# Splitting queries and keys into two float32r parts, with even and odd heads in two halves of the array

## The chip, the cores and the metric

The kernel runs on the 8 NeuronCores of one Trainium2 chip. Each core computes one of the 8 samples of the batch; nothing passes between cores. The metric is the device time of the slowest core in microseconds (us). It was 295.09 us in the median of 3 runs.

## The reference

A decoder layer with three residual blocks, each followed by a layer norm over 256 channels. Shapes are those of one core: 512 tokens, 256 channels, a context of 1601 tokens with 128 channels.

```python
x = layernorm(x + L0_attn(x))        # linear attention (elu + 1) with its own MLP of 1024 and an exact gelu
x = layernorm(x + L0_xattn(x, ctx))  # below
x = layernorm(x + L0_ffn(x))         # ternary weights, 8-bit activations, conv of 3 taps, silu

# L0_xattn: 16 heads of D = 16, scale = 1/4
q, k, v = heads(x @ Wq + bq), heads(x @ Wk + bk), heads(x @ Wv + bv)
att  = where(causal, einsum('hqd,hkd->hqk', q, k) * scale, -inf)        # 512 x 512 for each head
y    = einsum('hqk,hkd->hqd', softmax(att), v)
qc, kc, vc = heads(x @ Wcq + bcq), heads(ctx @ Wck + bck), heads(ctx @ Wcv + bcv)
attc = einsum('hqd,hkd->hqk', qc, kc) * scale                           # 512 x 1601 for each head
y    = y + einsum('hqk,hkd->hqd', softmax(attc), vc)
out  = y @ Wp + bp
```

The scores have to be close to float32, as what follows is rounded to 8 bits.

## The kernel before

**Stages.** Every engine has its own program, written out in order, with semaphores between them. TensorE computes the linear attention and its MLP first, then the projections of the context, then those of x; then comes the attention stage, which is what the change is about; the ternary feed-forward block ends the kernel.

**Halves, groups, chunks.** The 16 heads are worked on in two halves M = 0, 1 of 8 heads (`HB`). A half has four groups r: cross attention for heads 0 to 3 and 4 to 7, then self attention for the same. A group walks over tiles t of 128 keys (13 for the context, the last of 65; 4 for self), and the 4 heads of a tile make one or two *chunks* (`attention_plan`): a chunk is what one exponential reads, two banks of PSUM with up to 1024 scores per key. There are 64 chunks in a half (52 cross, 12 self); two chunks are a *turn*, so a half has 32 turns.

**Stacks.** A float32 product is made of bfloat16 products. `split_on` (lines 139 to 148) writes a tensor as three bfloat16 parts in four steps: cast, subtract, cast, subtract. Six of the nine pairs of parts are kept (`PAIRS`, line 39). DMAs on SyncE's queue (`stack`, `stack_keys`, lines 350 to 367) copy each part to its place in a *stack*: 6 x 16 = 96 rows per head for the 16 channels, and 3 more rows that add a shift (minus the row's maximum) against ones in the keys. So each head's scores for 128 keys are one matmul with 99 rows (`scores`, line 868). Context keys are stacked in `CKS`, self keys in `KS`, queries in `CQS` (one for each half) and `QS`.

**The order of work.** In a turn (loop at lines 973 to 987) TensorE issues: the scores of one chunk, the value products of the turn before (`values`, line 900: float32, 17 columns of the array for each of four heads, each head in its own 32 columns; the profile records each such matmul as two), the scores of the next chunk, then the *jobs* of the turn. The scores ring in PSUM has two places, so the scores of chunk n wait for exponential n - 2. ScalarE does nothing but exponentials here (line 599). Jobs share two banks (`B_JOB`); TensorE fills one and VectorE empties it. They are: the projections of the second half (turns -2 to 2), norms of keys and queries, a flag that says whether the cross scores are safe without a shift (`settle_flag`; they are, with this data), and in 13 or 14 turns of a half the 20 `smax` jobs: scores of 128 queries against their keys (line 934), of which VectorE masks the diagonal tile (line 1322) and takes the maxima (line 1324). Chunks of self attention get their causal mask by a matmul of 128 columns that adds it (line 871). The turns after a group's end also turn its sums over (line 908) and normalise them on VectorE; in half 1, turns 3 to 5 also project half 0 (lines 913 and 919).

**The start of the stage.** ScalarE reads each projection of half 0 with scale and bias into `F` (line 585) and VectorE splits it. SyncE copies the query stack of cross attention, waits for the flag, and then copies the self stacks. The split of the second half's context keys is done by POOL (line 469).

**The arena.** Weights of the first stages, and later the attention's buffers, lie in one carved region. SyncE's queue loads all weights at the start of the kernel, both ternary matrices among them (lines 337 and 338); VectorE takes the absolute sums of both (line 1182) and TensorE adds these over partitions (line 780) between the two halves of the MLP's first layer.

Of the kernel before, what the change touches and what calls it, by code (L numbers as in the profile page):

```python
# [7 lines left out]
BF16 = mybir.dt.bfloat16  # L8
ALU = mybir.AluOpType
ACT = mybir.ActivationFunctionType  # L10
AX = mybir.AxisListType
# [3 lines left out]
P = 128  # L15
# [27 lines left out]
SROWS = KROWS + NSPLIT  # L43

# [28 lines left out]
def attention_plan():  # L73

    groups = 2
    chunks = []
    for r in range(2 * groups):
        cross = r < groups
        for t in range(NKT if cross else NT):
            q0 = 0 if cross else t * P  # L80
            per = BANK // (S - q0)
            n = min(4, 2 * per)
            rows = P if not cross or t < NKT - 1 else LASTK
            chunks += [(r, rows, t, q0, S - q0, range(j, j + n), per) for j in range(0, 4, n)]
    return chunks
# [17 lines left out]
def self_max_plan():  # L103

    jobs = []
    for h in range(0, HB, 2):
        for g in (h, h + 1):
            jobs += [[(g, 3, 0)], [(g, 2, 0), (g, 0, 384)]]
        jobs.append([(h, 1, 0), (h + 1, 1, 256)])
    return jobs  # L110
# [28 lines left out]
def split_on(eng, src, rest, parts, done, M):  # L139

    count = M * SPLIT_STEPS
    eng.tensor_copy(parts[:, 0, :], src).then_inc(done, 1)
    eng.wait_ge(done, count + 1)
    eng.tensor_tensor(rest, src, parts[:, 0, :], ALU.subtract).then_inc(done, 1)
    eng.wait_ge(done, count + 2)
    eng.tensor_copy(parts[:, 1, :], rest).then_inc(done, 1)
    eng.wait_ge(done, count + 3)
    eng.tensor_tensor(parts[:, 2, :], rest, parts[:, 1, :], ALU.subtract).then_inc(done, 1)


def in_chunk(buf, rows, at, w, tiles, per):

    nb = -(-tiles // per)
    return buf[0:rows, at:at + nb * BANK].rearrange("p (b n) -> p b n", b=nb)[:, :, 0:per * w]


def build(nc, x, ctxT, qkvT, projT, fc1T, fc2T, wB, wpT, w1T, w2T, vec, rows, const, fill, out):
    with ExitStack() as ctx:
# [7 lines left out]
        HBS, BV = sb("HBS", [P, NHALF, 2]), sb("BV", [P, KC])  # L166
# [4 lines left out]
        CKF, CKSPL = sb("CKF", [P, SC]), sb("CKSPL", [P, NSPLIT, SC], BF16)  # L171
        CKS, KS = sb("CKS", [P, HB, SC], BF16), sb("KS", [P, HB, S], BF16)
# [15 lines left out]
        ARENA_WORDS = 23 * 1024 + 64  # L188
# [22 lines left out]
        QKVW, PW, F1W, F2W = carve([KC, 3 * C]), carve([KC, C]), carve([KC, HID]), carve([HT, C])  # L211
        W = [carve([KC, HID]), carve([HT, C])]
        X, XB, XF, X1 = (carve([NT, C]) for _ in range(4))
# [7 lines left out]
        WS, SW, ONES = sb("WS", [P, 2]), sb("SW", [P, 2]), sb("ONES", [P, P])  # L221
        RDEN = sb("RDEN", [P, NT, KC, HB])
# [7 lines left out]
        QS, CQS = carve([HB, S], BF16), [carve([HB, S], BF16) for _ in range(NHALF)]  # L230
        F = {n: [carve([S]) for _ in range(NHALF)] for n in ("q", "k", "cq")}
        SPL = {n: carve([NSPLIT, S], BF16) for n in ("q", "k", "cq")} | {"ck": CKSPL}
# [3 lines left out]
        NM, NMR, CNM, CNMR = (carve([P])[0:HB * NT] for _ in range(4))  # L236
        NMS = carve([NSPLIT, P], BF16)[0:HB * NT]
        CNMS = [carve([NSPLIT, P], BF16)[0:HB * NT] for _ in range(NHALF)]
        REC = [carve([NT, RH]) for _ in range(2)]
        stack_of = lambda n, M: {"q": QS, "k": KS, "cq": CQS[M], "ck": CKS}[n]  # L240
# [8 lines left out]
        SQT = [carve([HT, P], BF16) for _ in range(2)]  # L249
# [5 lines left out]

        def x_affine(name, M):

# [1248 lines left out]
```

## Time and profile before

| | |
|---|---|
| median of 3 runs | 295.09 us |
| profiled execution | 294.5 us |
| its slowest core, first to last instruction | 292.3 us |
| the eight cores | 290.4 to 292.3 us |
| TensorE busy | 256.8 us (88%) |
| ScalarE busy | 179.3 us (61%) |
| VectorE busy | 166.6 us (57%) |
| POOL busy | 35.9 us (12%) |
| mean granted TensorE clock, all cores | 0.955 to 0.964 |
| linear attention, its MLP, context and x projections | 0 to about 89 us |
| attention stage, first to last exponential | 89.7 to 238.4 us |
| ternary feed-forward block | 238.4 to 292.3 us |

A busy TensorE counts from the first record to the modelled end of the last, so it says that work was under way, not that the array was full. Engine PEld is TensorE's weight load. An idle engine costs time only where it is the one that the chain of waits runs through.

### The profile page before, as it was taken

What the parts mean: (1) busy time and instruction counts of PE and PEld (TensorE: products, weight loads), DVE (VectorE), ACT (ScalarE), POOL (GpSimd) and SP (SyncE); (2) the same over time, 40 slices, a digit from 0 to 9 for tenths busy, and PEclk for the clock granted to TensorE, in tenths of its full rate; (3) what the DMA queues carried; (4) which work ended last, traced back from release to release, by engine and by line L of the source; (5) the groups of instructions that cost most, each with busy time, mean ns of one, the idle gap of its engine ahead of it and who ended that gap; (6) DMA issues with size and microseconds to landing.
All of it is one profiled execution on the core that took longest, in us unless ns stands there. A gap on an engine that the chain in (4) does not pass through costs nothing.

```text
span 292.3 us, 4107 instructions; the slowest of 8 cores (290.4 to 292.3 us)
## 1 busy us (share of the span) xinstructions
PE 256.8 (88%) x1536; PEld 128.4 (44%) x1536; DVE 166.6 (57%) x391; ACT 179.3 (61%) x219; POOL 35.9 (12%) x48
## 2 busy tenths in 40 slices
PE   0799979999997999999999899999999985299482
PEld 0677758887652422332224324223322443245361
DVE  4047699933279838687501222577740136779696
ACT  2232366512556588878887687888799770337471
POOL 2330040001300029000000000000000000710012
PEclk9999989999999999999999999999999997579788
DMA  6999304900035600160026250000000000000002
GB/s 165 310 341 295 122 0 94 242 10 1 0 109 150 178 2 1 43 129 0 0 47 127 76 147 2 0 0 3 0 0 6 0 3 0 0 0 0 0 2 73
DMA packets 13424, 19.56 MB, mean 67 GB/s; under 512 B 1740, under 2 KB 10444, under 8 KB 13388
## 3 DMA queue, kind: packets, MB, share of 16 engines
q1 hardware_dynamic: 13400, 19.25, 24.1%
q8 instruction: 14, 0.23, 0.3%
q14 instruction: 10, 0.08, 0.1%
HBM read 9.03 MB, written 0.52 MB: 33 GB/s over the span
## 4 chain that ended last, share of the span: by engine, by line
PE 69%; DVE 14%; issue 5%; ACT 5%; DMA 3%; SPq 2%; POOL 1%; POOLq 0%; DVEq 0%; ACTq 0%
PE ps L868 19%; PE ps L900 19%; PE ps L688 8%; PE ps L767 5%; PE ps L934 3%; DMA ARENA<-in_qkvT 3%; SPq L322 2%; ACT ARENA L599 2%; DVE ARENA L1410 2%; PE ps L804 2%; DVE ARENA L1104 2%; PE ps L710 2%; PE ps L1051 1%; PE ps L919 1%; DVE ST L1095 1%
## 5 line engine op out<-in xcount | busy, mean ns | idle before, releaser
L599 ACT ACTIVATE ARENA<-ps 128x1024 f32<-128x1024 f32 (+3 forms) x128 | 121.8, 995 | 28.8 <-PE ps L868 23.4
L868 PE MATMUL ps<-ARENA,CKS 99*128 99x512 bf16 (+1 forms) x208 | 61.3, 383 | 3.8 <-DMA ARENA<-ARENA 1.5
L900 PE MATMUL ps<-ARENA,CVS 128*17 128x512 f32 (+1 forms) x416 | 54.7, 598 | 0.0
L868 PEld LDWEIGHTS ps<-ARENA,CKS 99*128 99x128 bf16 (+1 forms) x208 | 15.0, 99 | 56.3 <-ACT ARENA L599 40.9
L429 POOL TENSOR_TENSOR RS<-VE,HALFP 128x2 f32<-128x2 f32 (+1 forms) x12 | 8.8, 733 | 191.3 <-DVE VE L1099 191.3
L1324 DVE TENSOR_REDUCE ARENA<-ps 128x1 f32<-128x512 f32 (+3 forms) x64 | 29.2, 487 | 1.4
L688 PE MATMUL ps<-ARENA 128*128 128x256 f32 x112 | 26.5, 398 | 1.1 <-DMA ARENA<-in_qkvT 1.1
L688 PEld LDWEIGHTS ps<-ARENA 128*128 128x128 f32 x112 | 22.3, 201 | 4.9 <-DMA ARENA<-in_qkvT 1.5
L1322 DVE TENSOR_TENSOR ps<-ps,CON 128x128 f32<-128x128 f32 x64 | 16.5, 292 | 12.7 <-PE ps L934 12.7
L1270 DVE COPY ARENA<-ps 128x512 f32<-128x512 f32 x8 | 5.5, 690 | 25.9 <-PE ps L900 25.9
L900 PEld LDWEIGHTS ps<-ARENA,CVS 128*17 128x17 f32 (+1 forms) x416 | 6.9, 95 | 21.2 <-issue 19.5
L767 PE MATMUL ps<-ARENA 128*128 128x256 f32 x64 | 15.9, 412 | 0.0
L868 PE MATMUL ps<-ARENA,KS 99*128 99x512 bf16 (+3 forms) x64 | 14.6, 302 | 0.1
L767 PEld LDWEIGHTS ps<-ARENA 128*128 128x128 f32 x64 | 13.2, 208 | 2.1
L934 PE MATMUL ps<-KS,ARENA 96*128 96x512 bf16 (+3 forms) x64 | 13.3, 299 | 0.2 <-DVE ARENA L1324 0.2
L871 PE MATMUL ps<-MTB,IDB 128*128 128x128 bf16 x64 | 12.1, 220 | 0.0
L671 PE MATMUL ps<-CON,ARENA 128*128 128x128 f32 x16 | 3.6, 364 | 9.5 <-DMA CON<-in_const 7.7
L868 PEld LDWEIGHTS ps<-ARENA,KS 99*128 99x128 bf16 x64 | 6.1, 97 | 12.2 <-ACT ARENA L599 6.2
L804 PE MATMUL ps<-XT,WX 128*128 128x512 f32 x24 | 11.3, 600 | 0.2 <-ACT XT L575 0.2
L900 PE MATMUL ps<-ARENA,VS 128*17 128x512 f32 (+3 forms) x128 | 10.8, 436 | 0.0
L1276 DVE RECIPROCAL ARENA<-ps 128x16 f32<-128x16 f32 x8 | 2.1, 258 | 15.0 <-PE ps L908 15.0
L556 ACT ACTIVATE ARENA<-ps,VEC 128x256 f32<-128x256 f32 x16 | 6.7, 471 | 6.1 <-PE ps L767 6.1
(159 smaller groups left out, 341.3 us busy)
## 6 DMA issues: line engine op xcount, KB each, us to landing
CKS<-CKSPL SPq DMA_DIRECT2D x24, 200.1 KB, 4.2
ARENA<-ARENA SPq DMA_DIRECT2D x24, 128.0 KB, 2.5
KS<-ARENA SPq DMA_DIRECT2D x12, 128.0 KB, 2.4
ARENA<-in_fc1T SPq DMA_DIRECT2D x1, 1024.0 KB, 11.8
ARENA<-in_fc2T SPq DMA_DIRECT2D x1, 1024.0 KB, 15.1
ARENA<-in_w1T SPq DMA_DIRECT2D x1, 1024.0 KB, 16.7
ARENA<-in_w2T SPq DMA_DIRECT2D x1, 1024.0 KB, 15.4
WX<-in_wB SPq DMA_DIRECT2D x2, 512.0 KB, 13.3
```

The lines of the kernel that those rows point to most:

```text
L429: pool.tensor_tensor(RS[n][:, cols], VE[n][:, cols], HALFP[:, 0:k], ALU.pow).then_inc(rstd_ready[n], 1)
L556: act.activation(GT[:, m, u * TOK:(u + 1) * TOK], src, ACT.Gelu, bias=vcol(V_FC1 + m)).then_inc(freed["fc1"], 1)
L599: act.activation(in_chunk(PB[n % NPB], rows, 0, w, len(heads), per), in_chunk(ps, rows, (n % 2) * 2 * BANK, w, len(heads), per), ACT.Exp). ...
L688: last = pe.matmul(dst[:, t * C:(t + 1) * C], src[:, c, tok:tok + P], w[:, c, w0:w0 + C], start=(c == 0), stop=(c == tiles - 1))
L767: last = pe.matmul(bank(B_FC1[j], m % 2 * TOK, (m % 2 + 1) * TOK), F1W[:, c, m * P:(m + 1) * P], HTR[:, c, u * TOK:(u + 1) * TOK], start=( ...
L804: last = pe.matmul(dst, WX[:, M, w + k, :], XT[:, k, :], start=(k == 0), stop=(k == KC - 1))
L868: last = pe.matmul(ps[0:rows, dst:dst + w], k[0:SROWS, h, t * P:t * P + rows], q[0:SROWS, h, q0:S], start=True, stop=c < NCROSS)
L871: last = pe.matmul(ps[:, dst:dst + P], IDB[:, :], MTB[:, :], start=False, stop=True)
L900: last = pe.matmul(acc[32 * j:32 * j + VA, q0:S], v[0:rows, t, h, :], PB[n % NPB][0:rows, src:src + w], start=t == 0, stop=t == tiles - 1)
L934: last = pe.matmul(dst[:, col:col + w], QS[0:KROWS, h, i * P:(i + 1) * P], KS[0:KROWS, h, 0:w], start=True, stop=True)
L1322: link(dve.tensor_tensor(tile, tile, CON[:, K_MS:K_MS + P], ALU.add), m == len(SELF_MAX[n]) - 1)
L1324: last = dve.tensor_reduce(MX[:, h * NT + i:h * NT + i + 1], src[:, col:col + (i + 1) * P], AX.X, ALU.max)
```

## The change

- Queries and keys are split in **two float32r parts** in place of three bfloat16 ones; three pairs of parts are kept, so a head has 48 rows and two shift rows: 50 in place of 99.
- Even heads lie on partitions 0 to 49 of a stack and odd heads on 64 to 113, so a stack has half the columns and twice the bytes for each. The two heads of a chunk are issued one after the other, to different banks.
- The first part is written by whoever reads the projection from PSUM (bias only); the second is one subtraction (`rest_of_x`). The scale of 1/4 moves to the exponential, and the squares of the queries are taken from the first part.
- The query stack for cross attention is one for both halves, so that of half 1 is copied after the last cross scores of half 0, where before it was copied early. Rows of ones and zeros come from SBUF in place of HBM.
- Masks of a pair of heads follow both score matmuls. `smax` jobs are ordered so that heads in one job lie on one side.
- The arena is smaller: `W2` (the second ternary matrix) takes the place of the first weights and is loaded after the output projection of the linear attention; `X1` is `X`.

```diff
-NSPLIT = 3
-PAIRS = [(0, 0), (0, 1), (1, 0), (1, 1), (0, 2), (2, 0)]
+NSPLIT = 2
+PAIRS = [(0, 0), (0, 1), (1, 0)]
-SPLIT_STEPS, SPLIT_AT = 4, (1, 3, 4)
-KROWS = 16 * BLK
+KROWS = D * BLK
 SROWS = KROWS + NSPLIT
+SIDE = P // 2
...
-    eng.tensor_copy(parts[:, 0, :], src).then_inc(done, 1)
...
-    eng.tensor_tensor(parts[:, 2, :], rest, parts[:, 1, :], ALU.subtract).then_inc(done, 1)
+    eng.tensor_copy(parts[:, 0, :].bitcast(F32R), src).then_inc(done, 1)
+    eng.wait_ge(done, M * NSPLIT + 1)
+    eng.tensor_tensor(parts[:, 1, :].bitcast(F32R), src, parts[:, 0, :], ALU.subtract).then_inc(done, 1)
...
+def head_rows(stack, n, h, lo, hi):
+    side = h % 2 * SIDE
+    return stack[side:side + n, h // 2, lo:hi].bitcast(F32R)
...
-        CKS, KS = sb("CKS", [P, HB, SC], BF16), sb("KS", [P, HB, S], BF16)
+        CKS, KS, CQS, QS = sb("CKS", [P, HP, SCP]), sb("KS", [P, HP, S]), sb("CQS", [P, HP, S]), sb("QS", [P, HP, S])
...
+            load(W[0][:, :, :], by_rows(w1T), ternary_loaded)
...
+            sp.wait_ge(filled["q"], 2)
+            sp.wait_ge(filled["proj"], 2)
+            load(W2[:, :, :], by_rows(w2T), ternary_loaded)
+            sp.wait_ge(pool_setup, 6)
+            for side in (0, SIDE):
+                load(KS[side + KROWS:side + SROWS, :, :], ONES[0:32, :], key_ones_loaded)
+                for r in range(NSPLIT):
+                    load(CKS[side + KROWS + r:side + KROWS + r + 1, :, :], ONES[0:ONES_AT[0], 0:ONES_AT[1]], key_ones_loaded)
...
                         if pair[side] == part:
-                            load(dst[j:KROWS:BLK, :, :], SPL[name][:, part, :], stacked[name])
+                            for at in (0, SIDE):
+                                load(dst[at + j:at + KROWS:BLK, :, :], SPL[name][at:at + SIDE, part, :], stacked[name])
...
+            clear_shift()
             stack("cq", 0, 0)
             cross_shift(0)
             stack("q", 0, 0)
             stack("k", 1, 0)
-            stack("cq", 0, 1)
             sp.wait_ge(scores_ready, NCROSS // 2)
             stack_keys(1, (0,))
             self_shift(0)
             sp.wait_ge(scores_ready, NCROSS)
+            clear_shift()
+            stack("cq", 0, 1)
             stack_keys(1, (1,))
             cross_shift(1)
...
-                act.activation(F[name][0][:, :], src, ACT.Identity, scale=scale, bias=bias).then_inc(freed["xproj"], 1)
+                act.activation(SPL[name][:, 0, :].bitcast(F32R), src, ACT.Identity, bias=bias).then_inc(split_ready[name], 1)
...
-                                   in_chunk(ps, rows, (n % 2) * 2 * BANK, w, len(heads), per), ACT.Exp).then_inc(exp_done, 1)
+                                   in_chunk(ps, rows, (n % 2) * 2 * BANK, w, len(heads)), ACT.Exp, scale=SCALE).then_inc(exp_done, 1)
...
-                    last = pe.matmul(ps[0:rows, dst:dst + w], k[0:SROWS, h, t * P:t * P + rows], q[0:SROWS, h, q0:S],
-                                     start=True, stop=c < NCROSS)
-                    if c >= NCROSS:
-                        last = pe.matmul(ps[:, dst:dst + P], IDB[:, :], MTB[:, :], start=False, stop=True)
+                    last = pe.matmul(ps[0:rows, spot(n):spot(n) + w], head_rows(k, SROWS, h, t * P, t * P + rows),
+                                     head_rows(q, SROWS, h, q0, S), start=True, stop=c < NCROSS)
+                    if c >= NCROSS and n % 2:
+                        for dst in (spot(n - 1), spot(n)):
+                            last = pe.matmul(ps[:, dst:dst + P], IDB[:, :], MTB[:, :], start=False, stop=True)
...
+            def rest_of_x(name, M, src):
+                hi, lo = (SPL[name][:, part, :] for part in range(NSPLIT))
+                dve.wait_ge(split_ready[name], M * NSPLIT + 1)
+                dve.scalar_tensor_tensor(out=lo.bitcast(F32R), in0=src, scalar=half_bias(name, M), in1=hi,
+                                         op0=ALU.add, op1=ALU.subtract).then_inc(split_ready[name], 1)
...
-                    dve.tensor_scalar(f, src, scale, bias, ALU.mult, ALU.add).then_inc(job_freed, 1)
+                    hi = SPL[n][:, 0, :]
+                    dve.wait_ge(stacked[n], STACKED)
+                    dve.tensor_scalar(hi.bitcast(F32R), src, half_bias(n, 1), None, ALU.add).then_inc(split_ready[n], 1)
+                    rest_of_x(n, 1, src)
+                    dve.wait_ge(split_ready[n], 2 * NSPLIT)
+                    dve.sem_inc(job_freed, 1)
```

## Rows read from the trace of the kernel before

**Rows 1.** Busy time by stretch: from:to, length, engines (records), clock, DMA share, GB/s.

```profile
78.00:89.70 11.70, 10.22 (x38) 5.21 (x39) 8.18 (x19) 4.78 (x6) 0.00 (x0) 1.00 0.28 75
89.70:111.80 22.10, 21.41 (x122) 7.20 (x121) 14.95 (x26) 16.64 (x17) 4.28 (x2) 1.00 0.38 105
111.80:142.40 30.60, 30.39 (x194) 8.90 (x192) 23.74 (x69) 25.40 (x26) 5.02 (x3) 1.00 0.19 41
142.40:153.00 10.60, 10.55 (x67) 2.33 (x66) 1.27 (x5) 9.68 (x10) 0.00 (x0) 1.00 0.09 23
153.00:166.20 13.20, 11.90 (x119) 5.57 (x120) 3.17 (x7) 9.23 (x11) 0.00 (x0) 1.00 0.45 97
166.20:184.00 17.80, 17.52 (x119) 6.04 (x120) 4.06 (x8) 14.71 (x15) 0.00 (x0) 1.00 0.28 78
184.00:216.20 32.20, 32.20 (x206) 9.45 (x204) 23.50 (x67) 27.23 (x28) 0.00 (x0) 1.00 0.00 1
216.20:226.80 10.60, 10.55 (x67) 2.33 (x65) 1.27 (x5) 9.68 (x10) 0.00 (x0) 1.00 0.02 4
226.80:238.40 11.60, 11.55 (x117) 5.49 (x118) 2.29 (x5) 9.28 (x12) 0.00 (x0) 1.00 0.01 2
```

**Rows 2.** Groups by line and form: count | busy us, mean ns of one | idle before.

```profile
L599 ACT ACTIVATE ARENA<-ps 128x1024 f32<-128x1024 f32 x108 | 106.2, 1022 | 24.6 <-PE ps L868 21.9 <-PE ps L871 2.3
```

**Rows 3.** Timeline of ScalarE: start, length, operation, count, idle before and its releaser.

```profile
131.17 1.94 ACT L599 ACTIVATE ARENA<-ps 128x1024 f32<-128x1024 f32 x2 [0.50 <-PE ps L868]
142.48 3.92 ACT L599 ACTIVATE ARENA<-ps 128x1024 f32<-128x1024 f32 x4 [0.24 <-PE ps L868]
```

**Rows 4.** Timeline of TensorE, a turn with jobs and one without.

```profile
135.10 0.60 PE L868 MATMUL ps<-ARENA,CKS 99*128 99x512 bf16 x2
135.54 0.38 PE L934 MATMUL ps<-KS,ARENA 96*128 96x384 bf16 x2
135.76 0.60 PE L868 MATMUL ps<-ARENA,CKS 99*128 99x512 bf16 x2
...
145.99 1.06 PE L868 MATMUL ps<-ARENA,CKS 99*128 99x512 bf16 x4
146.99 1.05 PE L900 MATMUL ps<-ARENA,CVS 128*17 128x512 f32 x8
147.97 1.27 PE L868 MATMUL ps<-ARENA,CKS 99*128 99x512 bf16 x4
```

**Rows 5.** Groups by line and form, of matmuls and weight loads.

```profile
L868 PE MATMUL ps<-ARENA,CKS 99*128 99x512 bf16 x192 | 56.4, 382 | 3.7 <-DMA ARENA<-ARENA 1.5 <-issue 1.3 <-ACT ARENA L599 1.0
L804 PE MATMUL ps<-XT,WX 128*128 128x512 f32 x24 | 11.3, 600 | 0.2 <-ACT XT L575 0.2
L752 PEld LDWEIGHTS ps<-WC,CT 128*128 128x128 f32 x48 | 5.6, 192 | 0.1
```

**Rows 6.** Timeline of all engines, the start of the attention stage.

```profile
81.22 11.07 SPq L322 DMA_DIRECT2D ARENA<-ARENA  x12
85.74 1.88 PE L804 MATMUL ps<-XT,WX 128*128 128x512 f32 x4
86.64 0.14 DVE L1225 TENSOR_SCALAR FLAG<-PRD 1x1 int32<-1x1 f32 x1
89.10 1.02 PE L868 MATMUL ps<-ARENA,CKS 99*128 99x512 bf16 x4 [1.48 <-DMA ARENA<-ARENA]
```

**Rows 7.** Timeline of TensorE and VectorE, around the sums of the ternary weights.

```profile
31.19 3.69 PE L688 MATMUL ps<-ARENA 128*128 128x256 f32 x16
41.05 4.46 DVE L1182 TENSOR_REDUCE WS<-ARENA 128x1 f32<-128x2048 f32 x2
49.54 0.28 PE L780 MATMUL ps<-WS,ONES 128*128 128x2 f32 x2
```

**Rows 8.** DMA issues of the page: count, size, median us to landing.

```profile
ARENA<-in_w2T SPq DMA_DIRECT2D x1, 1024.0 KB, 15.4
```

**Rows 9.** Timeline of VectorE, while POOL splits the keys.

```profile
110.43 1.85 DVE L1224 TENSOR_TENSOR PRD<-PRD 1x1 f32<-1x1 f32 x1
```

More of the change, by code:

```diff
@@ L8 @@
 BF16 = mybir.dt.bfloat16
+F32R = mybir.dt.float32r
 ALU = mybir.AluOpType
@@ L80, in attention_plan @@
             q0 = 0 if cross else t * P
-            per = BANK // (S - q0)
-            n = min(4, 2 * per)
+            n = min(4, 2 * (BANK // (S - q0)))
             rows = P if not cross or t < NKT - 1 else LASTK
-            chunks += [(r, rows, t, q0, S - q0, range(j, j + n), per) for j in range(0, 4, n)]
+            chunks += [(r, rows, t, q0, S - q0, range(j, j + n)) for j in range(0, 4, n)]
     return chunks
@@ L105, in self_max_plan @@
     jobs = []
[L106 to L109, printed above, removed]
+    for h in range(0, HB, RH):
+        jobs += [[(g, 3, 0)] for g in range(h, h + RH)]
+        jobs += [[(g, 2, 0), (g, 0, 384)] for g in range(h, h + RH)]
+        jobs += [[(g, 1, 0), (g + 2, 1, 256)] for g in (h, h + 1)]
     return jobs
@@ L365, in stack_keys, with clear_shift @@
                             if pair[1] == part:
[L366 to L367 removed]
+                                for side in range(2):
+                                    load(CKS[side * SIDE + j:side * SIDE + KROWS:BLK, r * RH // 2:(r + 1) * RH // 2, :],
+                                         CKSPL[(2 * r + side) * n:(2 * r + side + 1) * n, part, :], keys_stacked[M][r])
             def shift(dst, parts, done):
[L371 to L372 removed]
+                for side in range(2):
+                    for r in range(NSPLIT):
+                        row = side * SIDE + KROWS + r
+                        load(dst[row:row + 1, :, :], parts[side * HP * NT:(side + 1) * HP * NT, r, :], done)
+            def clear_shift():
+                for side in (0, SIDE):
+                    load(CQS[side + KROWS:side + SROWS, :, :], ZEROS[:, :], cshift_cleared)
             def cross_shift(M):
@@ L593, in _ @@
                 for c in range(NCH):
-                    _, rows, _, _, w, heads, per = CHUNKS[c]
+                    _, rows, _, _, w, heads = CHUNKS[c]
                     n = M * NCH + c
@@ L1493 @@
         "wB": wB, "wpT": g["xattn_Wp"], "w1T": g["ffn_w1"].T, "w2T": g["ffn_w2"].T, "vec": vec, "rows": rows, "const": const,
-        "fill": np.stack([np.full((NSPLIT, HB * SC // 2), 0x3F803F80, np.uint32).view(np.float32),
-                          np.zeros((NSPLIT, HB * SC // 2), np.float32)]),
     }
```

215 lines of the change are left out of this document (99 added, 116 removed).

## The prediction

> **What bounds the kernel now.** I read the stretches first. From 89.7 to 238.4 us the attention stage runs, half of the kernel, at a granted clock of 1.00, the level of 2.4 GHz, throughout [rows 1]. In it TensorE is busy nearly all the time (32.20 of 32.20 us from 184.0 on), while ScalarE, whose exponentials fill the rest, is busy for 83 to 91% of a stretch. The averages over the whole span (88% and 61%) mix this stage with others that have little ScalarE work, so they say less. The exponentials of 1024 columns wait 24.6 us in all, 24.2 of it for scores of line 868 and masks of line 871 [rows 2].
>
> Then the timelines. ScalarE does two exponentials in 1.94 us and four in 3.92, and waits 0.50 or 0.24 us in between, for scores [rows 3]. The rows of TensorE show why [rows 4]. From 145.99 to 147.97 a turn without jobs takes 1.98 us: four score matmuls until 146.99 (1.00), the value products until 147.97 (0.98), and the next scores at once. With jobs there is 0.22 us more for each. Two score matmuls take 0.44 (135.10 to 135.54), so 0.22 each, 0.88 for four, and the other 0.12 of that 1.00 is what it costs to go on to the value products, which use the array in strips of 32 columns. So TensorE's program sets the turn: 1.98, 2.20 or 2.42 us. ScalarE alone would need less: one exponential lasts 1.02 us [rows 2] and two in a row 1.94, so they start 0.92 apart, 1.84 a turn; four in 3.92 are 0.97 apart, 1.93 a turn. The two engines are close, and that caps what faster scores can bring.
>
> **Scores (term 1).** A chunk has two heads, one even and one odd. If a float32r matmul streams 512 columns as fast as bfloat16, and two of them in different halves of the array overlap, a head pair takes 0.22 in place of 0.44. No row shows float32r or two halves at once. The bounds: 0.22 (full overlap at the rate of [rows 4]), 0.44 (no overlap, same rate), 0.94 (float32 rate: line 804 has 24 records in 11.3 us, two records to a matmul, so 0.94 for one [rows 5]; with overlap this is one head pair). I take 0.22, because the value products in [rows 4] already show four heads side by side in one array, 8 records in 0.98 us where two records alone take 0.94.
>
> The Trainium skill, "TensorE: Matmul & The Clock Gate", Part 3, gives 3.07 times for four row tiles, so 77% of the ideal. By that a head pair would be an estimated 0.29 us, and a turn 0.14 longer than in my sum, still hidden behind ScalarE except where two jobs fall.
>
> With 0.22 TensorE needs 0.98 + 0.44 + 0.12 = 1.54 us a turn, 1.76 with a job, 1.98 with two. Weights of four bytes load in 0.12 us each by throughput (48 in 5.6 us [rows 5]), less than a score matmul's 0.22, so I cost them at nothing; without that cover it would be up to 0.12 x 4 a turn. Now by stretch [rows 1]:
> - The two with maxima jobs (111.8 to 142.4 and 184.0 to 216.2) take 62.8 us for 54 exponentials, 27 turns, 2.33 each. There are about 1.5 jobs a turn, so TensorE averages 1.88 and ScalarE 1.84 to 1.93. I take 1.95, as the two hand over to each other twice a turn: 52.7, so 10.1 less. In the first VectorE is busy for 23.74 us in 13 turns, 1.83 a turn, and it gets no faster there; it would be at 94%. I take 1.5 off for that: **8.6**.
> - The two without jobs (142.4 and 216.2 on) hold 10 exponentials each in 10.6 us. At 1.9 a turn they take 9.5: **2.0** for both, with a little left to the first self chunks in them.
> - The opening (89.7 to 111.8, 17 exponentials) is bound by float32 projections, 1.88 us each [rows 6]. 8.5 turns save at most 0.44 each, 3.7; I take **3.0**.
> - From 166.2 to 184.0, 15 exponentials, the same count gives at most 3.3; the output projections stay. **2.8**.
>
> **Self attention (term 2).** Four groups, 8 head pairs each. Each pair now runs scores in the half array and then two masks through all rows. Halving the scores is worth 4.4 us: 5120 columns a group at 0.22 for 512 are 2.2, half of it saved, four times. Against it stands a change of the array's division on each side of the masks, 64 of them. The only price in the rows is the 0.12 above, for another change (to column strips): 64 x 0.12 = 7.7 us. Bounds: 4.4 gained to 3.3 lost. I take **0**, between them.
>
> The rule that speaks against the change here is in the Trainium skill, "TensorEngine Tiling (Array Packing)", Tiling Modes: changing the tiling mode, not merely the tile, drains the engine. By it the 3.3 would be paid and the sum be 3.3 higher; by the trace's rows it stays open, as scores and masks there use the same division.
>
> **Start of the stage (term 3).** The flag is out at 86.78, but the first scores start at 89.10, held for 1.48 us by a copy of the query stack [rows 6]. The split had four steps on VectorE, of which the third part was the last to be copied; now ScalarE writes the first part and VectorE needs one operation. The number of copies is the same, 6, and so are their bytes. TensorE works on a job until 87.6 anyway. So at most 1.5 is won, at least 0; I take **1.2**. The 12 copies take SyncE's queue 11.07 us, 0.9 each; those of the self stacks start at the flag as before, and are wanted only by the first maxima job at 111.8.
>
> **Costed at nothing.** (a) The late load of the second ternary matrix. It is issued when the second output projection ends, at 34.9 by the rows (31.19 and 3.69), and SyncE holds the ones (6 small copies) behind it. VectorE wants it at 41.05 and TensorE at 49.54; the sums were done at 45.51, so there are 4.0 us to spare [rows 7]. A megabyte that queued behind others landed after 15.4 us [rows 8]; by that it would come at 50.3, the sums at 54.8, and TensorE stall for 5.2, which is the upper bound. It is alone now and has 10 us until it costs anything, so 0. (b) Query copies for half 1, now after the last cross scores of half 0: 2 clears, 6 copies and then 6 of keys that are needed only 26 chunks later. The first 8 take 8 x 0.9 = 7.2 us and the landing of the last, and the 12 self chunks between give 13.2; 0, and if that stretch shrinks by the 1.1 a group of term 2, up to 1 us shows. (c) POOL's split of the keys has two steps less. While it ran, a VectorE operation on one element took 1.85 us [rows 9]; half as long a collision can save up to 1.7; 0. (d) Projection jobs hold their bank for one more reading of PSUM, three times; the next job is a turn away. (e) The key split has two steps less on VectorE, at a time when TensorE is dense. (f) The feed-forward block is untouched.
>
> **The sum.** 8.6 + 2.0 + 3.0 + 2.8 + 0 + 1.2 = 17.6. The profiled execution took 294.5 (span 292.3 and 2.2 around it), 0.6 below the median of 295.09. 294.5 - 17.6 = **277 us**. Its own range is 269 to 286: all ScalarE idle in the stage is 148.7 - 121.8 = 26.9, which with term 3 gives 266 as a floor that can't be quite reached, and the other end adds 3.3 of term 2, 5.2 of (a) and some of (b).
>
> **Rivals.**
> 1. *VectorE or hand-overs bind the maxima turns.* For: 94% is not reached by an engine that waits for TensorE and for its own results. Against: it keeps up today with gaps. At 2.2 us a turn there the 8.6 shrinks to 3: **283 us**.
> 2. *The halves don't overlap*, so the change does not do what it says: 0.44 for a head pair. For: no row shows two matmuls with different rows at once. Against: column strips do overlap. Only term 3 stays, and between nothing and 7.7 us is lost at the masks: **296 us**.
> 3. *float32r streams at float32's rate*, slower than before. A head pair then takes 0.94 with overlap, 0.50 more, so 1.0 more for each of the 52 cross turns of both halves: 52 us; the self groups add 2.5 each, 10; 40 maxima jobs go from 0.22 to 0.94, 29. **386 us**. It decides from about 0.50 us for a head pair on: 0.06 more than now, in 104 chunks, is 6 us, the 2% that a measurement of this kernel can tell from no change. For: operands are four bytes wide, as those of line 804. Against, in the rows, only that a float32 matmul is two records and so two passes at least, which a form of its own need not be. The Trainium skill, "FP8 and Floating Point Precision", TensorE Precision Notes, has true float32 in four passes and the reduced form truncated as it is read, which speaks for one pass; no row here shows it.
>
> **Chances.** Forecast 0.70, rival 1 0.12, rival 2 0.10, rival 3 0.08. The range 268 to 290 holds the first two and leaves out the others, 0.18. Faster by over 2% means under 289.2: the first two, 0.82. Rival 2 is within 2%: 0.10. Slower: 0.08.
>
> **What would show it.** Score matmuls of one chunk that start within some 0.02 us of each other and take 0.22 together confirm term 1; starts 0.22 apart mean rival 2; two records for each float32r matmul rival 3. ScalarE's idle before line 599 should fall from 26.9 us to about 10. In maxima turns the exponentials should start within 0.98 of each other; if they don't and VectorE is over 95% busy, rival 1. In the self groups the distance from a score to the mask tells term 2, and the idle before line 1182 tells (a). The forecast is wrong above all if TensorE still sets the cross turns.

## The result and the profile after

The runs of the changed kernel stand to those of the kernel before as 0.9895 to 1, with a 95% interval of 0.9866 to 0.9924: 1.05% faster, some 3 us, where I had forecast 17.6. That is a sixth of it, inside the 2% that I called no change, and above 290, the end of my range: its profiled execution took 291.1 us (span 288.9) against 294.5 (292.3) before. In many runs of this case one die's cores work at a lower clock; the comparisons leave these out, and spans given below are those of cores whose mean clock was 0.945 or more.

From the page of the changed kernel, a group of instructions: line, engine, operation and tiles, count, busy us, mean ns, then the idle time before them by what ended it (float32r is written f32 here).

```profile
L894 PE MATMUL ps<-CQS,CKS 50*128 50x512 f32 (+1 forms) x208 | 50.9, 480 | 4.4 <-issue 1.5
```

Line 617 is the exponential (599 before), line 894 the scores (868), line 898 the masks (871), line 928 the value products (900). One record for a score matmul, where a float32 one has two [rows 5]: it is one pass. But 24.6 us of idle time before the exponentials of 1024 columns [rows 2] became only 20.5, not some 10, in this row of the groups with shapes kept apart (core 7):

```profile
L617 ACT ACTIVATE ARENA<-ps 128x1024 f32<-128x1024 f32 x108 | 105.9, 1024 | 20.5 <-PE ps L894 15.4 <-PE ps L898 3.9
```

Six of the eight stretches of core 7 (the two without jobs are in the table below), cut at the starts of the same exponentials as [rows 1] (us; busy time of PE, PEld, DVE, ACT, POOL with the number of records; granted clock; DMA share; GB/s):

```profile
89.60:111.10 21.50, 20.54 (x125) 7.63 (x123) 7.72 (x12) 16.61 (x18) 4.14 (x2) 1.00 0.25 70
111.10:139.00 27.90, 26.98 (x192) 10.21 (x188) 23.98 (x69) 25.20 (x27) 0.99 (x1) 1.00 0.25 45
149.40:164.50 15.10, 13.59 (x118) 5.99 (x122) 3.17 (x7) 9.31 (x11) 0.00 (x0) 0.99 0.73 153
164.50:182.90 18.40, 18.25 (x121) 6.69 (x122) 4.06 (x8) 14.77 (x15) 0.00 (x0) 0.92 0.26 73
182.90:211.30 28.40, 28.40 (x205) 10.86 (x202) 23.14 (x67) 27.06 (x28) 0.00 (x0) 1.00 0.00 1
221.70:235.00 13.30, 13.30 (x116) 5.90 (x120) 2.27 (x5) 9.38 (x12) 0.00 (x0) 1.00 0.01 2
```

Start and end lie as before: the first exponential at 89.6, and 53.9 us after the last. The stage itself went from 148.6 to 145.4 us. From exponential to exponential, by the two timelines (a core without the clock's fall told of below has 144.3 in all):

| stretch | before | after | forecast of its change | measured |
|---|---|---|---|---|
| opening, 17 exponentials | 22.1 | 21.5 | -3.0 | -0.7 |
| first maxima, 26 | 30.6 | 27.9 | -3.7 | -2.7 |
| no jobs, 10 | 10.6 | 10.4 | -1.0 | -0.2 |
| self attention and half boundary, 11 | 13.15 | 15.2 | 0 | +2.0 |
| with output projections, 15 | 17.85 | 18.4 (17.45) | -2.8 | +0.5 (-0.4) |
| second maxima, 28 | 32.2 | 28.4 | -4.9 | -3.8 |
| no jobs, 10 | 10.6 | 10.4 | -1.0 | -0.2 |
| self attention, 11 | 11.5 | 13.2 | 0 | +1.8 |

(In brackets: cores without the fall.) So 6.5 of the 8.6 came in the maxima turns, next to nothing in the others, and both self stretches grew. TensorE's timeline on core 7 shows the prices (start, us from first start to last end, line and tiles, count, and in brackets the idle before):

```profile
123.90 0.50 PE L894 MATMUL ps<-CQS,CKS 50*128 50x512 f32 x2
124.24 0.40 PE L962 MATMUL ps<-KS,QS 48*128 48x512 f32 x1
...
142.48 0.97 PE L894 MATMUL ps<-CQS,CKS 50*128 50x512 f32 x4
143.38 1.05 PE L928 MATMUL ps<-ARENA,CVS 128*17 128x512 f32 x8
144.36 0.49 PE L894 MATMUL ps<-CQS,CKS 50*128 50x512 f32 x2
...
148.61 0.50 PE L894 MATMUL ps<-QS,KS 50*128 50x512 f32 x2
149.04 0.28 PE L898 MATMUL ps<-MTB,IDB 128*128 128x128 bf16 x2
149.25 0.44 PE L894 MATMUL ps<-QS,KS 50*128 50x384 f32 x2
```

A head pair followed by a matmul of the same division takes 0.34 us (123.90 to 124.24), not 0.22; one followed by value products or masks, which use the array in another division, about 0.43 (148.61 to 149.04). The shortest turn without jobs lasts 1.88 (142.48 to 144.36), against 1.98 before [rows 4] and my 1.54. And a pair with its masks takes 0.64 (148.61 to 149.25).

### The profile page after: what moved, and what is told of

Its sections match the earlier page's. It is cut to its first block, busy times and chain, and to the rows that moved or that the text cites. A ratio compares the mean times of both kernels' runs of the same rounds, so it can differ in the third digit from the quotient of the medians.

```text
span 288.9 us, 4096 instructions; the slowest of 8 cores (285.5 to 288.9 us)
## 1 busy us (share of the span) xinstructions
PE 251.6 (87%) x1536; PEld 133.9 (46%) x1536; DVE 154.8 (54%) x366; ACT 179.1 (62%) x219; POOL 31.9 (11%) x48
## 4 chain that ended last, share of the span: by engine, by line
PE 68%; DVE 14%; issue 5%; ACT 5%; DMA 4%; SPq 2%; POOL 1%; POOLq 0%; DVEq 0%
PE ps L928 19%; PE ps L894 16%; PE ps L706 8%; PE ps L785 5%; ACT ARENA L617 3%; DMA ARENA<-in_qkvT 3%; PE ps L898 2%; SPq L329 2%; PE ps L962 2%; DVE ARENA L1436 2%; PE ps L822 2%; DVE ARENA L1131 2%; PE ps L728 2%; PE ps L947 1%; PE ps L1078 1%
## 5 line engine op out<-in xcount | busy, mean ns | idle before, releaser
L894 PE MATMUL ps<-CQS,CKS 50*128 50x512 f32 (+1 forms) x208 | 50.9, 480 | 4.4 <-issue 1.5
L894 PEld LDWEIGHTS ps<-CQS,CKS 50*128 50x128 f32 (+1 forms) x208 | 20.4, 182 | 55.5 <-ACT ARENA L617 42.9
L1350 DVE TENSOR_REDUCE ARENA<-ps 128x1 f32<-128x384 f32 (+2 forms) x64 | 29.2, 487 | 1.4
L706 PEld LDWEIGHTS ps<-ARENA 128*128 128x128 f32 x112 | 22.1, 199 | 4.8 <-DMA ARENA<-in_qkvT 1.4
L785 PEld LDWEIGHTS ps<-ARENA 128*128 128x128 f32 x64 | 13.2, 209 | 2.0
L894 PE MATMUL ps<-QS,KS 50*128 50x512 f32 (+3 forms) x64 | 13.2, 410 | 0.3 <-ACT ARENA L617 0.2
L962 PE MATMUL ps<-KS,QS 48*128 48x512 f32 (+3 forms) x64 | 12.1, 319 | 0.8 <-DVE ARENA L1350 0.8
L822 PE MATMUL ps<-XT,WX 128*128 128x512 f32 x24 | 11.5, 608 | 0.2 <-ACT XT L594 0.2
L928 PE MATMUL ps<-ARENA,VS 128*17 128x512 f32 (+3 forms) x128 | 11.7, 468 | 0.0
L894 PEld LDWEIGHTS ps<-QS,KS 50*128 50x128 f32 x64 | 6.0, 183 | 11.4 <-issue 5.4
L962 PEld LDWEIGHTS ps<-KS,QS 48*128 48x128 f32 x64 | 9.4, 186 | 2.3 <-DVE ARENA L1350 1.6
## 6 DMA issues: line engine op xcount, KB each, us to landing
ARENA<-in_fc1T SPq DMA_DIRECT2D x1, 1024.0 KB, 12.1
ARENA<-in_w1T SPq DMA_DIRECT2D x1, 1024.0 KB, 17.6
WX<-in_wB SPq DMA_DIRECT2D x2, 512.0 KB, 12.5
```

The lines of the kernel that those rows point to most:

```text
L706: last = pe.matmul(dst[:, t * C:(t + 1) * C], src[:, c, tok:tok + P], w[:, c, w0:w0 + C], start=(c == 0), stop=(c == tiles - 1))
L785: last = pe.matmul(bank(B_FC1[j], m % 2 * TOK, (m % 2 + 1) * TOK), F1W[:, c, m * P:(m + 1) * P], HTR[:, c, u * TOK:(u + 1) * TOK], start=( ...
L822: last = pe.matmul(dst, WX[:, M, w + k, :], XT[:, k, :], start=(k == 0), stop=(k == KC - 1))
L894: last = pe.matmul(ps[0:rows, spot(n):spot(n) + w], head_rows(k, SROWS, h, t * P, t * P + rows), head_rows(q, SROWS, h, q0, S), start=True ...
L928: last = pe.matmul(acc[32 * j:32 * j + VA, q0:S], v[0:rows, t, h, :], PB[n % NPB][0:rows, src:src + w], start=t == 0, stop=t == tiles - 1)
L962: last = pe.matmul(dst[:, col:col + w], head_rows(QS, KROWS, h, i * P, (i + 1) * P), head_rows(KS, KROWS, h, 0, w), start=True, stop=True)
```

## The experiments

**Again, on the chip of the second group of runs.**

> The changed kernel unchanged, as the reference for the others on this chip. All theories: 0.989 of the kernel before; attention stage 144.2 to 145.4 us from first to last exponential where the clock stays at its upper level.

Ratio 0.9871, interval 0.9821 to 0.9921; spans 287.2 in the median, the kernel before 291.1 on that chip, and 291.5 and 291.7 on two others. Against these the rest is read.

**Two heads in the same half of the array.** Cross chunks take heads (0, 2) and (1, 3), so nothing can overlap by halves.

```diff
-        chunks += [(r, rows, t, q0, S - q0, range(j, j + n)) for j in range(0, 4, n)]
+        chunks += [(r, rows, t, q0, S - q0, h)
+                   for h in (((0, 2), (1, 3)) if cross else [range(j, j + n) for j in range(0, 4, n)])]
```

> The changed kernel with heads (0, 2) and (1, 3) in a chunk of cross attention in place of (0, 1) and (2, 3): two score matmuls that follow each other there lie in the same half of the array; self attention is as it was. Theory A (the halves do overlap; a head pair in float32r takes 0.33 us for that reason): the pair rises to 0.5 us or more, 0.17 or more in each of 104 chunks, stage 10 to 18 us longer than that of the changed kernel, ratio 1.02 to 1.05. Rival B (no overlap; 0.33 has another reason): stage within 1 us of the changed kernel.

Spans 300.6 (297.9 to 302.0, four of them), 13.4 more. TensorE's timeline of core 4, in a stretch whose granted clock was 1.00, with the second score matmul once more by itself:

```profile
231.64 0.73 PE L894 MATMUL ps<-CQS,CKS 50*128 50x512 f32 x2
231.98 0.39 PE L894 MATMUL ps<-CQS,CKS 50*128 50x512 f32 x1
232.30 1.05 PE L928 MATMUL ps<-ARENA,CVS 128*17 128x512 f32 x8
```

A pair takes 0.66 with the change to the value products, in place of 0.43. So the halves do overlap, which is worth 0.2 a pair, and rival 2 is out. The second matmul starts 0.34 after the first: 0.34, not 0.22, is what one float32r score matmul takes before the next in its half.

**The same two parts in bfloat16.** The whole layout is kept (50 rows, halves, masks, jobs), only the type of parts and stacks is narrower.

```diff
-F32R = mybir.dt.float32r
+F32R = mybir.dt.bfloat16      # and the stacks, parts, ones and zeros in two bytes
```

> The changed kernel with two bfloat16 parts in place of two float32r ones, same rows, same halves, half the bytes in all stacks (the result is less exact). Theory A1 (operands of four bytes, above all weight loads of 0.19 us against 0.10, are what keeps a head pair at 0.33 us): the pair falls to 0.22 to 0.27 and cross turns become those of ScalarE, 5 to 9 us below the changed kernel, ratio 0.96 to 0.975. Rival A2 (overlap of two row halves itself gives no more): the pair stays at 0.31 to 0.34, and only the copies get shorter, within 1.5 us of the changed kernel, ratio 0.985 to 0.992.

Spans 277.75 (276.1 to 279.2), 9.5 less than the changed kernel, just beyond what I expected; the stage 134.4, 10 less. Groups with shapes kept apart, and TensorE's timeline, both of core 7:

```profile
L620 ACT ACTIVATE ARENA<-ps 128x1024 f32<-128x1024 f32 x108 | 103.9, 1024 | 13.0 <-PE ps L897 9.8 <-PE ps L901 2.6
L897 PEld LDWEIGHTS ps<-CQS,CKS 50*128 50x128 bf16 x192 | 9.6, 93 | 54.4 <-ACT ARENA L620 42.3 <-issue 11.2
```

```profile
97.77 0.39 PE L897 MATMUL ps<-CQS,CKS 50*128 50x512 bf16 x2
98.09 2.05 PE L821 MATMUL ps<-WX,XT 128*128 128x128 f32 x16
100.07 0.39 PE L897 MATMUL ps<-CQS,CKS 50*128 50x512 bf16 x2
...
108.99 0.39 PE L897 MATMUL ps<-CQS,CKS 50*128 50x512 bf16 x2
109.22 0.38 PE L965 MATMUL ps<-KS,QS 48*128 48x512 bf16 x2
```

The pair needs 0.32 with a change of division behind it (97.77 to 98.09) and 0.23 without (108.99 to 109.22), both 0.11 less, and ScalarE's idle time falls to 13.0. A load of weights lasts 93 ns where the changed kernel has 186 (19.3 us for 192). The four bytes cost most of what I missed. This run alone does not say whether they cost at the load or in the stream, and its copies and splits are smaller too; the next run keeps the types, the copies and the splits as they are.

**Half the keys in the weights.** 64 of 128 keys of each cross tile are loaded, in float32r; the other scores are left out. The stream stays at 512 columns.

```diff
-  last = pe.matmul(ps[0:rows, ...], head_rows(k, SROWS, h, t * P, t * P + rows),
+  keys = SIDE if c < NCROSS and rows == P else rows
+  last = pe.matmul(ps[0:keys, ...], head_rows(k, SROWS, h, t * P, t * P + keys),
```

> The changed kernel with only 64 of the 128 keys of a tile in each cross score matmul (the other half of the scores is left out; queries stay 512 columns, exponentials stay whole). Theory G (what float32r adds to a head pair, 0.11 us over bfloat16, is the load of 128 columns of four-byte weights, 0.19 us each, which isn't hidden): the pair falls from 0.33 to 0.27 us or less, stage 4 to 8 us shorter. Rival H (it is the streaming of four-byte queries or a fixed cost of the form): the pair stays at 0.33, stage within 1 us.

Spans 284.85, 2.35 less; the stage 141.4, 2.9 less, where I expected 4 to 8. Weight loads and timeline of core 5:

```profile
L895 PEld LDWEIGHTS ps<-CQS,CKS 50*64 50x64 f32 x192 | 13.8, 130 | 51.7 <-ACT ARENA L617 39.7 <-issue 11.4
```

```profile
140.48 0.45 PE L895 MATMUL ps<-CQS,CKS 50*64 50x512 f32 x2
140.86 1.05 PE L929 MATMUL ps<-ARENA,CVS 128*17 128x512 f32 x8
```

The pair takes 0.38 with the change (140.48 to 140.86), some 0.05 less than with 128 keys, though as many columns stream. So the time is at the load: 128 four-byte columns cost 0.11 a pair, 64 cost 0.055. The gain at the end is below what I expected: the two stretches without jobs fell only from 10.4 to 10.3 and 10.1, as ScalarE, which needs 1.84 for a turn by itself, holds part of the pairs there (shown under term 1).

The Trainium skill, "TensorE: Matmul & The Clock Gate", Weight-path perf modes, says that the fast load of weights is on for 128 of them when their type is not float32. The rows agree for float32r as for a four-byte type: 186 ns against 93.

**Masks in two halves.** Each self score's mask is added by products of 64 rows in the head's own half, so the array's division stays; the constants for it are a second copy of the mask with its sides swapped.

```diff
-  if c >= NCROSS and n % 2:
-      for dst in (spot(n - 1), spot(n)):
-          last = pe.matmul(ps[:, dst:dst + P], IDB[:, :], MTB[:, :], start=False, stop=True)
+  if c >= NCROSS:
+      side = h % 2 * SIDE
+      for half in range(2):
+          w_ = (MSB if half * SIDE == side else MSW)[side:side + SIDE, :]
+          at = spot(n) + half * SIDE
+          last = pe.matmul(ps[:, at:at + SIDE], w_, IDB[side:side + SIDE, side:side + SIDE], start=False, stop=half == 1)
```

> The changed kernel with the causal mask added inside each head's own half of the array (two matmuls of 64 rows and 64 columns, after each head's scores, in place of one of 128 rows and 128 columns), so that no matmul through all 128 rows stands between scores. Theory C (each change between the halves and the full array costs about 0.11 us; 64 of them are what made self attention 3.8 us slower than before): the self stretches shrink by 2 to 3.5 us each, 4 to 7 us in all, ratio 0.966 to 0.977. Rival D (the cost is in the mask matmuls and their weight loads, of which there are now twice as many): no gain or up to 3 us loss, ratio 0.988 to 1.0.

Spans 283.75, 3.45 less. On core 7 the two self stretches took 12.99 and 11.21 us in place of 15.2 and 13.2, 4.2 less, and the two before them 0.25 less each, with the first self chunk in them. On two of the four cores of this execution that count, the first of the two took 14.0 and 14.1, as TensorE idled 2.3 to 2.4 us between the halves; why is open. TensorE, core 7:

```profile
148.96 0.51 PE L899 MATMUL ps<-QS,KS 50*128 50x512 f32 x2
149.31 0.20 PE L906 MATMUL ps<-IDB,MSB 64*128 64x64 bf16 x1
149.31 0.22 PE L906 MATMUL ps<-IDB,CON 64*128 64x64 bf16 x2
149.35 0.19 PE L906 MATMUL ps<-IDB,MSB 64*128 64x64 bf16 x1
149.38 0.42 PE L899 MATMUL ps<-QS,KS 50*128 50x384 f32 x2
```

Two heads with masks now take 0.42 us (148.96 to 149.38), four mask products and all, where the changed kernel needs 0.64. The mask products of the two halves overlap, so they stream 128 columns' time less, which is 0.055 at 0.22 for 512; the other 0.17 is an estimate of what the two changes of division cost, with what the loads of weights around them wait for. No run kept the changes and halved the columns.

**No branch at the flag.** TensorE and VectorE, both at once, only wait for the flag and don't read and branch on it; the path for unsafe scores, which this data never takes, is left out. First in the changed kernel, then the same edit in the kernel before.

```diff
   pe.wait_ge(flag_ready, M + 1)
-  safe = pe.value_load(FLAG[0:1, M:M + 1], min_val=0, max_val=1)
-  with pe.If(safe == 0):
-  ...
-  with pe.Else():
-      pe.sem_inc(g_filled, NG)
```

> The changed kernel without the two branches on the safety flag on TensorE and VectorE (it leaves out the fallback that computes maxima of the cross scores, which this data never takes; both engines still wait for the flag). Theory E (TensorE's own load and test of the flag, not the query copies, holds the first scores at 89.1 us and again the first scores of half 1, and the second idle of 1.5 us lets the clock fall to its level of 1.2 GHz for some 2 to 4 us on five of eight cores): first exponential 1.0 us earlier or more, the gap between the halves shrinks from 1.9 to under 1 us, no half-clock stretch there; 2.5 to 4.5 us below the changed kernel, ratio 0.975 to 0.981. Rival F (the copies of the query stack land at about 88 and hold the scores anyway): first exponential at most 0.3 us earlier and under 1.5 us in all, ratio 0.984 or more.

> The kernel before, without the two branches on the safety flag on TensorE and VectorE (it leaves out the fallback, which this data never takes). Taken with the same edit of the changed kernel, where the idle ahead of the first exponential fell from 1.67 to 0.65 us and the gap between the halves by 1.5 us. Theory K (term 3 of the sum was real but hidden: before, copies of the query stack end at 88.2 and would hold the scores until about 88.9 even without the branch): here the first idle falls by at most 0.5 us; the gap between the halves falls by 1.0 to 1.5. Rival L (the copies were never in the way): the first idle falls by 0.9 us or more here too, and nothing of term 3 exists.

Changed kernel: 284.65, 2.55 less. Kernel before: 288.55 against 291.65, 3.1 less. TensorE at the start of the stage: the changed kernel (core 7), it without the branch (core 1), and the kernel before without the branch (core 1):

```profile
89.07 0.72 PE L894 MATMUL ps<-CQS,CKS 50*128 50x512 f32 x4 [1.26 <-DVE ARENA L1336]
```

```profile
88.43 0.72 PE L874 MATMUL ps<-CQS,CKS 50*128 50x512 f32 x4 [0.24 <-issue]
```

```profile
88.20 1.02 PE L849 MATMUL ps<-ARENA,CKS 99*128 99x512 bf16 x4 [0.27 <-DMA ARENA<-ARENA]
```

The 1.48 us that the trace puts on a copy in [rows 6] are there with other releasers in the changed kernel (1.26, on VectorE), and they go when the branch goes, in both. With the query copies of the kernel before the hold is still only 0.27, against theory K. So those copies held the stage for at most 0.27 us, and the rest was the reading and testing of the flag. The edit takes it out on both engines, but it is TensorE's that counts: with the edit the scores start at 88.43, before the operation of VectorE that the trace names as releaser has ended (88.97). The same shows between the halves: the stretch with the boundary falls from 13.15 to 11.74 in the kernel before and from 15.0 to 13.5 in the changed one. The branch costs both alike. It explains why term 3 brought nothing, not why the change as a whole brought little.

**POOL's split after the flag.** POOL starts the split of the second half's keys when the flag is written, not with the first exponential of that turn. Once with the masks in two halves, in the changed kernel, in two groups of runs; and once alone in the kernel before.

```diff
-  pool.wait_ge(scores_ready, 2 * (TURN_JOBS[0][0][("flag",)] + 1))
+  pool.wait_ge(flag_ready, 2)
```

> The changed kernel with the causal mask added inside each head's half of the array, and with POOL's split of the second half's context keys started after the second flag in place of before it. Theory I (the one-element operation of the flag takes 2.4 us because it collides with POOL's 3.6 us subtraction, and the late VectorE then holds TensorE twice, 0.36 and 0.44 us, and ScalarE for 0.98): the stretch of chunks 17 to 43 falls from 27.9 to 26.5 to 27.2 us; with the 4.2 us of the masks 5 to 6 us below the changed kernel, ratio 0.968 to 0.974. Rival J (the collision moves to the maxima and costs the same): 27.9 us or more in that stretch, ratio 0.975 or more.

> The changed kernel with masks inside the halves and POOL's split after the flag, timed once more for an interval: ratio 0.966 to 0.974 by the spans of its first runs (281.7 against 291.1 us).

> The kernel before with only POOL's split of the second half's keys started after the second flag. Theory I (the collision of POOL's subtraction with the flag's one-element operation holds VectorE and through it TensorE): chunks 17 to 43 fall from 30.6 by 0.5 to 1.2 us here too. Rival: TensorE is so full here that the late VectorE costs nothing, within 0.2 us.

VectorE and POOL, changed kernel (core 7), and a wait of TensorE behind them; then the same place with the edit (core 5):

```profile
108.48 3.61 POOL L149 TENSOR_TENSOR CKSPL<-CKF,CKSPL 128x1602 fp32r<-128x1602 f32 x1
...
109.74 2.36 DVE L1250 TENSOR_TENSOR PRD<-PRD 1x1 f32<-1x1 f32 x1
...
114.19 0.49 PE L962 MATMUL ps<-KS,QS 48*128 48x512 f32 x1 [0.44 <-DVE ARENA L1350]
```

```profile
109.80 0.15 DVE L1260 TENSOR_TENSOR PRD<-PRD 1x1 f32<-1x1 f32 x1
...
111.88 3.61 POOL L149 TENSOR_TENSOR CKSPL<-CKF,CKSPL 128x1602 fp32r<-128x1602 f32 x1
```

One element on VectorE took 2.36 us beside POOL's subtraction and 0.15 without it. It is not slowed in proportion but held: it ends when POOL's subtraction ends, at 112.10 and 112.09, and so it did before the change (110.43 and 1.85 [rows 9]; POOL's ran from 109.04 for 3.24, to 112.28). The stretch of the first maxima jobs went from 27.9 to 27.0. In the kernel before, where the same operation took 1.85 [rows 9], the edit gives 30.3 for 30.6 there and spans of 291.1 for 291.65: 0.3 to 0.5. So the collision that I costed at nothing became 0.5 us longer and about 0.6 dearer, as VectorE's lateness now meets turns that are shorter. With both edits the changed kernel has spans of 281.7 (291.1 before, same chip) and 282.2 (291.65): by these medians 0.968 of the kernel before, and faster than both kernels. There is no interval for it.

## Why the prediction was wrong, point by point

**Term 1, the step that failed.** "I take 0.22" for a head pair was right in its two reasons, which were the risky ones. float32r streams in one pass at bfloat16's rate, and the halves overlap (0.2 a pair when they can't). What failed is the sentence behind it: the loads of weights, "less than a score matmul's 0.22, so I cost them at nothing". I had written their price down, up to 0.12 each, and then hid them behind a stream that ran in the same half. In the half that is to receive them four-byte weights wait: 0.22 of stream and 0.11 of load make the 0.34 that the timeline shows, 64 columns give 0.27 (0.38 less 0.11 for the change to the next operation), two-byte weights 0.23. In two-byte parts the stage is 10 us shorter, of the 17.6 that I promised. I summed a throughput (48 loads in 5.6 us) where I should have asked on which half each load waits, and for the maxima turns alone it came near: 6.5 of 8.6, as two jobs a turn leave more to gain than the loads take.

My picture of the turn had a gap too, which changed little in the sum. I took it that TensorE's program sets the turn, at 1.98 before. ScalarE and TensorE of the changed kernel (core 7): one exponential and one pair by themselves, then the merged line of the stretch; last, ScalarE before (core 1):

```profile
141.88 1.02 ACT L617 ACTIVATE ARENA<-ps 128x1024 f32<-128x1024 f32 x1
142.96 0.49 PE L894 MATMUL ps<-CQS,CKS 50*128 50x512 f32 x2
137.02 11.78 ACT L617 ACTIVATE ARENA<-ps 128x1024 f32<-128x1024 f32 x12 [0.20 <-PE ps L894]
```

```profile
146.64 3.91 ACT L599 ACTIVATE ARENA<-ps 128x1024 f32<-128x1024 f32 x4 [0.24 <-PE ps L868]
```

The pair of 142.96 could have followed that of 142.48 after 0.34. It starts after 0.48, 0.05 behind the end of the exponential (142.90) that frees its place in the ring. So the engines hold each other in turns without jobs: TensorE waits for a place, ScalarE for scores. Twelve exponentials in 11.78 us start 0.98 apart, 1.96 a turn, more than TensorE's 1.88 or ScalarE's 1.84. Before, four exponentials took 4.16 us, from 142.48 [rows 3] to 146.64, so 2.08 a turn: the 1.98 of [rows 4] is the shorter of two kinds of turn. In two-byte parts twelve take 11.43, an estimated 1.89 a turn. The pair's 0.34 costs in this round trip as it would in TensorE's program.

The estimate that I drew from the Trainium skill, "TensorE: Matmul & The Clock Gate", Part 3, an overlap of 77% for four row tiles, gave 0.29 a pair. With four bytes the pair is dearer (0.34), with two it is cheaper (0.23), so the loss here is not one of overlap.

**Opening and projection turns.** I forecast 5.8 and got 1.1 on cores without the clock's fall. A turn with a projection, on TensorE, core 7 of the changed kernel and core 1 of the kernel before:

```profile
97.02 0.50 PE L894 MATMUL ps<-CQS,CKS 50*128 50x512 f32 x2
97.45 1.05 PE L928 MATMUL ps<-ARENA,CVS 128*17 128x512 f32 x8
98.43 0.50 PE L894 MATMUL ps<-CQS,CKS 50*128 50x512 f32 x2
98.86 2.05 PE L818 MATMUL ps<-WX,XT 128*128 128x128 f32 x16
100.84 0.50 PE L894 MATMUL ps<-CQS,CKS 50*128 50x512 f32 x2
```

```profile
97.07 0.60 PE L868 MATMUL ps<-ARENA,CKS 99*128 99x512 bf16 x2
99.03 1.95 PE L800 MATMUL ps<-WX,XT 128*128 128x128 f32 x16
100.81 0.60 PE L868 MATMUL ps<-ARENA,CKS 99*128 99x512 bf16 x2
```

Each score pair now stands between operations of another division and takes 0.43, hardly less than two bfloat16 scores (0.44 [rows 4]). And the projection, the same sixteen matmuls, takes 1.98 until the next scores (98.86 to 100.84), where it took 1.78 (99.03 to 100.81), when scores and projections used the same division. So this turn did not shrink by 0.44 but grew, from 3.74 to 3.82. In two-byte parts the projection takes 1.98 as well (98.09 to 100.07, in the rows of that run above), so the 0.20 is not the four bytes. There the two stretches lose 1.4 and 1.3 us more. The other 2.0 that I forecast go with the changes of division around whatever uses all rows, which I had priced only at the masks; that is read from these rows, and no run isolates it.

**Term 2.** I took 0 between 4.4 gained and 3.3 lost; the self stretches lost 3.8, beyond that end. I set a price in a row against a hope, and took the middle. But that the loss lies so near the 3.3 is luck. In two-byte parts the same two stretches take 13.25 and 11.95, only 0.6 more than before. So 3.2 of the 3.8 went with the four bytes, which the bound did not hold, and the 64 changes of division ate the 4.4 and 0.6 more: an estimate of 0.08 each, not 0.12. The rule of the Trainium skill, "TensorEngine Tiling (Array Packing)", Tiling Modes, that changing the mode drains the engine, speaks for a loss here, and this trace agrees that the changes take time: 0.64 for a pair with masks against 0.42 with masks in the same division.

**Term 3.** 1.2 us forecast, 0.1 measured. The releaser in [rows 6] was the last semaphore, and the cause of at most 0.27 us; TensorE sat in its flag test anyway. In the row TensorE's wait begins at 87.6 and the flag is out at 86.78: I noted both and did not ask what TensorE's program does in between.

**Costed at nothing.** (a) held: VectorE waits for the late matrix only 0.56 us, and TensorE's use is 4 us away. VectorE's timeline, core 7:

```profile
41.87 4.48 DVE L1208 TENSOR_REDUCE WS<-ARENA 128x1 f32<-128x2048 f32 x2 [0.56 <-DMA ARENA<-in_w2T]
```

(b) held as to the copies: what holds the scores of half 1 is the flag test. But I had not looked at TensorE's clock there. In the changed kernel TensorE waits 1.24 to 1.51 us at the boundary, and on five of eight cores the granted clock then falls. TensorE on core 7 and on core 5 of the changed kernel, the same place in the kernel before (core 1), then the granted clock over 2 us in the changed kernel, on core 7 and on core 5 (columns as in the stretches above):

```profile
163.92 0.59 PE L894 MATMUL ps<-CQS,CKS 50*128 50x512 f32 x2 [1.51 <-issue]
163.54 0.51 PE L894 MATMUL ps<-CQS,CKS 50*128 50x512 f32 x2 [1.51 <-issue]
```

```profile
165.60 0.59 PE L868 MATMUL ps<-ARENA,CKS 99*128 99x512 bf16 x2 [1.25 <-issue]
```

```profile
164.00:166.00 2.00, 2.00 (x12) 0.41 (x12) 0.00 (x0) 1.02 (x1) 0.00 (x0) 0.55 0.64 180
```

```profile
164.00:166.00 2.00, 2.00 (x22) 0.72 (x24) 0.00 (x0) 1.75 (x2) 0.00 (x0) 1.00 0.70 204
```

0.55 is near the lower of the two levels, 1.2 GHz. The five cores lose about 1 us by it, and their spans are 287.5 to 288.9, the other three's 285.5 to 287.3. The length of the wait does not tell the cores apart: the five had idled 1.24 to 1.51 us, the three 1.40 to 1.51. Before the change TensorE idled 0.85 to 1.25 there and no core fell, nor did cores 0 and 1 of the changed kernel without the branch, where the wait is gone. So the wait is the likely cause, and it is not shown what decides. (c) missed: 0.6 us lost in place of a gain, by POOL against VectorE. For (d) and (e) no run was made.

**Rivals.** Rival 1 (VectorE) did not come: it is busy for 23.98 of 27.90 us in the first maxima stretch and 23.14 of 28.40 in the second. Rival 3 did not come, by the single records. The case that came, TensorE still setting the turns because of the loads, was named as what would make the forecast wrong, but had no price and no chance of its own. Priced (0.12 for each of 104 head pairs is 12.5), it would have put the kernel at 289.5, near what was measured.

**The account.** The forecast for the stage, without term 3, was 148.6 - 16.4 = 132.2 us; measured were 144.3 on a core without the clock's fall. The two-byte form reaches 134.4, so the four bytes, the hidden load above all, hold 9.9 of the 12.1 us: 3.2 in the self stretches and 6.7 in the cross turns, where halving the loads alone gave 2.9. Of the 2.2 that are left, the opening and the projection turns make 2.0 and self attention 0.6; in the turns without jobs the two-byte form is 0.5 behind the forecast and in the maxima turns 0.9 ahead of it. The masks in halves are worth 4.2 to 4.7 in the four-byte form. That is not to be added to the 9.9, as 3.2 of these lie in the self stretches too; two-byte parts with such masks were not run. The start (1.1), POOL (0.6) and the clock (1.0, on five cores) hold the rest.

## What to carry to other kernels

When two matmuls are to share the array, cost each half as its own engine: its load of weights and its stream in sequence until a row shows them overlapped, and a change of division on each side of whatever uses all rows. A releaser that a trace names is only the last of several; look at what the waiting engine's own program does (a value read, a branch) before giving the wait to a transfer. Read several turns of a loop, not one: with two places between two engines each can hold the other, and the turn is longer than either needs. And a price that you have written down as "up to" belongs in a rival with a chance.

## What the runs showed of the hardware

- A load of 128 weight columns is recorded with 93 ns in two bytes and 186 in four (50 rows); of 64 columns in four bytes with 130. In the same half of the array the next matmul starts 0.34 us after one of 512 columns with four-byte weights, 0.23 with two-byte ones: two-byte loads are hidden there, four-byte ones are not. Why one is and the other is not, these runs don't tell apart.
- Two matmuls of 50 rows in different halves overlap fully: 0.23 us for 512 columns each in two bytes, where one alone takes 0.22.
- A float32 projection through all rows takes 0.20 us more (1.98 against 1.78) between scores in half the array than between scores in the same division.
- TensorE's read of a flag with its branch held it for 1.0 us at the start (1.26 against 0.24, with VectorE's branch left out too), and the stretch with the boundary between the halves was 1.4 to 1.5 longer by it.
- Waits of TensorE of 1.24 to 1.51 us were followed by a lower granted clock (0.55 over 2 us on core 7) on five of eight cores, and waits of 1.40 to 1.51 by 1.00 on the other three, of the same execution.
- An operation of VectorE on one element took 2.36 us beside a float32r subtraction on POOL, until that ended, and 0.15 us without.
